# Cross-attention and expert block: attention on small float32 tiles, with one written-out order for the whole program

## What was changed

Every engine gets one order for all four batches, written out, in place of the loop; PSUM rings follow it. Scores are float32 products on tiles of 32 rows by 64 columns without key blocks and without splitting queries; sums and weighing are separate float32 products, and the attention comes out with channels on partitions, so its transposes go. Reciprocals of the sums are spread over partitions by a round trip through a scratch tensor in memory. The second normalisation moves behind the router product, with expert weights centred once. The last addition goes to ScalarE and GpSimd for three batches. The attention's low part is formed by VectorE, from SBUF.

```diff
-R_STEP = ["S0", "S1", "S2", "S3", "q2", "q3", "S4", "S5", "S6", "S7", "Q0", "W0", "W1", "Q1", "U0", "U1", "U2", "U3",
-          "W2", "W3"]
+RING_R = (
+    "K0 K1 K2 K3 Q00 Q01 S00 S01 S02 S03 Q02 Q03 V0 V1 S04 S05 S06 S07 Q10 Q11 S10 S11 S12 S13 Q12 Q13 "
...
-            def scores(b, p):
-                k = take(ring_r, b, f"S{p}")
-                c, i = p // 2, p % 2
-                passes(ps_r[k][:, :],
-                       three(kbd[:, c, i, :], kbd[:, KC + c, i, :], q_hi[:, c, :], q_lo[:, c, :])).then_inc(s_full, 1)
+            def scores(b, r):
+                pe.wait_ge(q_ok, ring_r.count(f"Q{b}{2 * r + 1}"))
+                out = [ps_r[take(f"S{b}{4 * r + i}")] for i in range(4)]
+                for j in range(2):
+                    c = 2 * r + j
+                    for i in range(4):
+                        rows_in = slice(HD * i, HD * (i + 1))
+                        mmi = pe.matmul(out[i][j * T:(j + 1) * T, :], k_sb[rows_in, c, b * T:(b + 1) * T],
+                                        q_sb[rows_in, c, :], start=True, stop=True)
+                        if j == 1 and i % 2 == 1:
+                            mmi.then_inc(s_full, 1)
+            def sums(b, g):
+                k = take_one(ring_v, f"s{b}{g}", v_free)
...
+                for n in range(NT):
+                    for i in range(4):
+                        mmi = pe.matmul(ps_v[k][HD * i:HD * (i + 1), 0:P],
+                                        sum_ones[:, n, :, :].rearrange("p a m -> p (a m)"),
+                                        probs[:, 4 * g + i, n * P:(n + 1) * P], start=n == 0, stop=n == NT - 1)
+                mmi.then_inc(v_full, 1)
+            def weigh(b, g):
+                bank = [ps_v[take_one(ring_v, f"v{b}{2 * g + j}", v_free)] for j in range(2)]
...
                 for i in range(4):
-                    p = 4 * g + i
-                    mmi = pe.matmul(ps_v[k][:, i * VW:(i + 1) * VW], probs[:, p, t * P:(t + 1) * P],
-                                    vbd[:, p, :], start=True, stop=True)
-                mmi.then_inc(v_full, 1)
+                    for j in range(2):
+                        rows_in = slice(T * j, T * (j + 1))
+                        mmi = pe.matmul(bank[j][HD * i:HD * (i + 1), :], v_sb[rows_in, b, g, HD * i:HD * (i + 1)],
+                                        probs[rows_in, 4 * g + i, :], start=True, stop=True)
+                        if i == 3:
+                            mmi.then_inc(v_full, 1)
-            def att_transpose(b, t):
-                pe.wait_ge(v_free, ring_v.count(b, f"v{t}1"))
-                transposes(b, f"c{t}", chunks(att, t))
...
+            def expert_means():
+                k = take_one(ring_v, "m0", v_free)
+                pe.wait_ge(average_ok, 1)
+                pe.wait_ge(ffn_in, 48)
+                passes(ps_v[k][:, 0:FW], [(average[:, :], dr_raw[:, c, :]) for c in range(KC)]).then_inc(v_full, 1)
+            def x1_transpose(b, t):
+                pe.wait_ge(x1_ok, NT * b + t + 1)
+                transposes(f"n{b}{t}", chunks(xs, NT * b + t))
@@ SyncE @@
+            def spread(b, g):
+                sp.wait_ge(v_free, ring_v.count(f"s{b}{g}"))
...
+                sp.dma_start(scratch[g, :, :], rz[:, g, :]).then_inc(rz_out, 16)
...
+                sp.wait_ge(rz_out, 16 * (2 * b + g + 1))
+                for i in range(4):
+                    of_head = scratch[g, HD * i:HD * i + 2 * NT, :].rearrange("(a r) m -> a (r m)", a=1)
+                    sp.dma_start(att[HD * i:HD * (i + 1), 2 * g:2 * g + 2, :].rearrange("p j n -> p (j n)"),
+                                 of_head.broadcast_to([HD, 2 * S])).then_inc(spread_ok, 16)
@@ ScalarE @@
+            def query_out(b, m):
+                act.wait_ge(mm_full, ring_r.count(f"Q{b}{m}", every=True))
+                act.activation(q_sb[:, m, :], ps_r[ring_r.bank(f"Q{b}{m}")][:, :], ACT.Identity,
+                               bias=bq_sb[:, m:m + 1]).then_inc(q_ok, 1)
+            def att_hi(b, c):
+                act.wait_ge(v_free, ring_v.count(f"v{b}{c}"))
+                act.copy(attt_hi[:, :, c, :], att[:, c, :].rearrange("p (t n) -> p t n", t=NT)).then_inc(attt_hi_ok, 1)
...
+            def take_up(b, t):
...
+                act.copy(up_out[:, t, :], ps_r[ring_r.bank(f"U{b}{t}")][:, :]).then_inc(u_free, 1)
...
-            def query_lo(part, bb, m):
-                dve.wait_ge(q_hi_ok, KC * bb + m + 1)
-                dve.scalar_tensor_tensor(q_lo[:, m, :], ps_r[ring_r.bank(part, CHUNK[m])][:, :], bq_sb[:, m:m + 1],
-                                         q_hi[:, m, :].bitcast(F32), ALU.add, ALU.subtract).then_inc(mm_free, 1)
@@ VectorE @@
+            def att_lo(b, c):
+                dve.wait_ge(attt_hi_ok, KC * b + c + 1)
+                dve.tensor_tensor(attt_lo[:, :, c, :], att[:, c, :].rearrange("p (t n) -> p t n", t=NT),
+                                   attt_hi[:, :, c, :].bitcast(F32), ALU.subtract).then_inc(attt_lo_ok, 1)
+            def product(b, c):
+                dve.wait_ge(spread_ok, 64 * (2 * b + c // 2 + 1))
+                dve.wait_ge(v_full, ring_v.count(f"v{b}{c}"))
+                dve.tensor_tensor(att[:, c, :], ps_v[ring_v.bank(f"v{b}{c}")][:, :], att[:, c, :], ALU.mult
+                                  ).then_inc(v_free, 1)
@@ GpSimd @@
+            def add_up(b, t):
+                pool.wait_ge(u_free, NT * b + t + 1)
+                xt = xs[:, NT * b + t, :]
+                pool.tensor_tensor(xt, up_out[:, t, :], xt, ALU.add).then_inc(out_ok, 1)
```

The start of the new TensorE order:

```diff
+            hs_transpose(0, 0)
+            hs_transpose(0, 1)
...
+            keys(0)
+            hs_transpose(0, 2)
+            hs_transpose(0, 3)
...
+            keys(1)
...
+            query(0, 0)
+            query(0, 1)
+            expert_means()
+            scores(0, 0)
+            query(0, 2)
+            query(0, 3)
```

More of the change, by code:

```diff
@@ L68, with __init__ @@
 class Ring:
-    def __init__(self, banks, order, before=(), apart="", last=()):
+    def __init__(self, banks, uses, apart={}):
         self.banks = banks
         self.apart = apart
[L78 to L116, removed]
+        self.all = uses.split()
@@ L127, in build @@
     NP = NH // 2
-    VW = 2 * HD + 2
     FW = EI + E
@@ L335, in _ @@
+            spread(2, 1)
+            spread(3, 0)
+            spread(3, 1)
+            store(0, 0)
+            store(0, 1)
+            store(0, 2)
+            store(0, 3)
+            store(1, 0)
+            store(1, 1)
+            store(1, 2)
+            store(1, 3)
+            store(2, 0)
+            store(2, 1)
+            store(2, 2)
+            store(2, 3)
+            store(3, 0)
+            store(3, 1)
+            store(3, 2)
+            store(3, 3)
             sp.wait_ge(stored, 16 * B * NT)
-        def rows(v, n):
-            return v.rearrange("(a h) -> a h", a=1).broadcast_to([n, H])
@@ L381, in query @@
                 passes(ps_r[k][:, :], pairs).then_inc(mm_full, 1)
-            def keys(m):
-                k = take(ring_r, BEFORE, f"K{m}")
-                passes(ps_r[k][:, 0:B * T], [(wk[:, c, m * P:(m + 1) * P], ctx_clean[:, c, :]) for c in range(KC)]
-                       ).then_inc(mm_full, 1)
-            def values(j):
-                k = take(ring_r, BEFORE, f"V{j}")
-                passes(ps_r[k][:, :], [(ctx_clean[:, c, j * P:(j + 1) * P], wv[:, c, :]) for c in range(KC)]
-                       ).then_inc(mm_full, 1)
@@ L410, in att_transpose, with keys @@
-            def att_transpose(b, t):
-                pe.wait_ge(v_free, ring_v.count(b, f"v{t}1"))
-                transposes(b, f"c{t}", chunks(att, t))
-            def project(b, t):
-                pe.wait_ge(t_free, ring_t.count(b, f"c{t}"))
-                k = take(ring_r, b, f"W{t}")
+            def keys(half):
+                for m in range(KC):
+                    bank = ps_r[ring_r.bank(f"K{m}")]
+                    chunks_in = (2 * half, 2 * half + 1)
+                    mmi = passes(bank[:, 0:B * T],
+                                 [(wk[:, c, m * P:(m + 1) * P], ctx_clean[:, c, :]) for c in chunks_in],
+                                 start=half == 0, stop=half == 1)
+                    if half == 1:
+                        mmi.then_inc(mm_full, 1)
@@ new lines, in values @@
+            def values(j):
+                k = take(f"V{j}")
+                pe.wait_ge(wv_in, 16)
+                passes(ps_r[k][:, :], [(ctx_clean[:, c, j * P:(j + 1) * P], wv_raw[:, c, :]) for c in range(KC)]
+                       ).then_inc(mm_full, 1)
+            def scores(b, r):
[9 more added lines that the diff above has]
+                            mmi.then_inc(s_full, 1)
@@ new lines, in down @@
+            def down(b, t):
+                if (b, t) == (0, 0):
+                    pe.wait_ge(ffn_hi_ok, 2)
+                    pe.wait_ge(ffn_lo_ok, 2)
+                k = take_one(ring_v, f"f{b}{t}", v_free)
+                pe.wait_ge(t_free, ring_t.count(f"n{b}{t}"))
```

(336 more changed lines are left out.)

1204 lines of the change are left out of this document (559 added, 645 removed), and 3 rows, old and new, of the table RING_R.

## The computation

```python
# x: 4 x 512 x 512; context: 4 x 64 x 512; 16 heads of 32; 8 experts of 16, top 2; float32
h = layernorm(x)
q, k, v = h @ Wq.T + bq, ctx @ Wk.T + bk, ctx @ Wv.T + bv          # split into 16 heads
s = clip(q k^T / sqrt(32), -50, 50); s = where(attend, s, -50)      # 512 x 64 for each head
p = softmax(s); p = p / (p.sum(-1) + 1e-8)
delta = clip(rs, 0, 0.3) * ((p @ v) @ Wo.T + bo)
x = x + layernorm(delta) * gamma + beta
n = layernorm(x)
w = softmax(n @ router.T); gate = w * top2_mask(w)
x = x + sum_e gate_e * (silu(n @ down_e.T) @ up_e.T)
```

## Where the time went without the edit

| What | Value |
|---|---|
| Median of the timed runs | 267.18 us |
| Span of the profiled execution | 270.2 us |
| TensorE (PE) busy | 236.5 us, 88% |
| VectorE (DVE) busy | 199.3 us, 74% |
| ScalarE (ACT) busy | 103.0 us, 38% |
| GpSimd (POOL) busy | 58.0 us, 21% |
| Chain that ended last | PE 55%, DVE 28%, DMA 5% |

### One profiled run, no edit

The page is one execution under the profiler, slowest core; times in us unless marked ns, Lnnn a source line. Parts: engine busy times, 40 slices in busy tenths (PEclk is TensorE's granted clock), DMA queues, the critical chain, the costliest instruction groups (busy, mean ns, idle before and its releaser), DMA issues.

```text
span 270.2 us, 3828 instructions
## 1 busy us (share of the span) xinstructions
PE 236.5 (88%) x1184; PEld 190.6 (71%) x1184; DVE 199.3 (74%) x522; ACT 103.0 (38%) x184; POOL 58.0 (21%) x100
## 2 busy tenths in 40 slices
PE   0239989979999999999999999999999899997283
PEld 0227846778776889888678888976788788875171
DVE  3597799263798798848988798399786461899954
ACT  2510365470502638651325596221536110204410
POOL 3800705024030320701020252010320000103200
PEclk9999999995999999999999999999999557999869
DMA  6939960000000000000030000004000000020204
GB/s 231 364 111 261 327 225 2 0 1 2 0 0 0 2 1 1 2 0 0 13 146 0 0 0 0 0 0 155 1 0 0 2 0 0 0 81 0 78 0 155
DMA packets 9298, 14.62 MB, mean 54 GB/s; under 512 B 1602, under 2 KB 2626, under 8 KB 9284
## 3 DMA queue, kind: packets, MB, share of 16 engines
q1 hardware_dynamic: 8256, 13.65, 14.4%
q10 hardware_dynamic: 1028, 0.80, 1.3%
HBM read 10.25 MB, written 4.19 MB: 53 GB/s over the span
## 4 chain that ended last, share of the span: by engine, by line
PE 55%; DVE 28%; DMA 5%; issue 4%; ACT 4%; ACTq 2%; SPq 0%; POOL 0%; DVEq 0%
PE ps_r L346 34%; PE ps_v L406 8%; PE ps_t L363 7%; PE ps_v L437 4%; DMA stage<-wq_t 3%; DVE ln_st L761 3%; DVE d_st L854 2%; DVE wv L863 2%; DVE attt_lo L775 2%; DVE xs L938 2%; DMA bv_bc<-bv 2%; DVE wq_hi L1026 1%; DVE wk L836 1%; DVE vbd_all L813 1%; PE ps_v L440 1%
## 5 line engine op out<-in xcount | busy, mean ns | idle before, releaser
L406 PE MATMUL ps_v<-dr_raw,stage 128*128 128x66 f32 x256 | 36.0, 300 | 2.9 <-ACT dr_raw L635 1.5
L406 PEld LDWEIGHTS ps_v<-dr_raw,stage 128*128 128x128 f32 x256 | 35.1, 218 | 3.9 <-ACT dr_raw L635 1.8
L346 PE MATMUL ps_r<-hst_hi,wq_hi 128*128 128x512 f32 x64 | 27.4, 428 | 1.5 <-DVE hst_lo L775 1.5
L566 ACT CAST attt_hi<-ps_t 128x512 fp32r<-128x512 f32 x32 | 17.7, 588 | 28.2 <-PE ps_t L363 27.7
L346 PE MATMUL ps_r<-wo_hi,attt_hi 128*128 128x512 f32 x64 | 27.9, 436 | 0.0
L1117 POOL TENSOR_TENSOR xs<-xs,beta_bc 128x512 f32<-128x512 f32 (+1 forms) x16 | 20.1, 1287 | 32.5 <-ACT wv L579 18.5
L590 ACT ACTIVATE q_hi<-ps_r,bq_sb 128x512 fp32r<-128x512 f32 x16 | 11.0, 688 | 41.4 <-PE ps_r L346 33.0
L346 PE MATMUL ps_r<-hst_lo,wq_hi 128*128 128x512 f32 x64 | 26.6, 416 | 0.0
L346 PE MATMUL ps_r<-hst_hi,wq_lo 128*128 128x512 f32 x64 | 26.4, 413 | 0.0
L346 PE MATMUL ps_r<-wo_lo,attt_hi 128*128 128x512 f32 x64 | 26.1, 408 | 0.0
L346 PE MATMUL ps_r<-wo_hi,attt_lo 128*128 128x512 f32 x64 | 26.0, 406 | 0.0
(11 more groups left out here) (115 smaller groups left out, 474.2 us busy)
## 6 DMA issues: line engine op xcount, KB each, us to landing
out<-xs SPq DMA_DIRECT2D x16, 256.0 KB, 2.1
xs<-x SPq DMA_DIRECT2D x1, 2048.0 KB, 12.7
xs<-x SPq DMA_DIRECT2D x2, 512.0 KB, 3.8
stage<-wq_t SPq DMA_DIRECT2D x1, 1024.0 KB, 8.7
wk<-wk_t SPq DMA_DIRECT2D x1, 1024.0 KB, 11.8
xs<-x SPq DMA_DIRECT2D x1, 1024.0 KB, 13.7
wv<-wv_t SPq DMA_DIRECT2D x1, 1024.0 KB, 5.4
stage<-wo_t SPq DMA_DIRECT2D x1, 1024.0 KB, 7.3
```

The source lines that it names most:

```text
L346: last = pe.matmul(dst, w, m, start=start and i == 0, stop=stop and i == n - 1)
L406: mmi = pe.matmul(ps_v[k][:, i * VW:(i + 1) * VW], probs[:, p, t * P:(t + 1) * P], vbd[:, p, :], start=True, stop=True)
L566: act.copy(dst, ps_t[ring_t.bank(part, use)][:, 0:c * P].rearrange("p (c n) -> p c n", c=c)).then_inc(done, 1)
```

## Forecast, written ahead of the run

TensorE was taken to bound the kernel: 71.5 us leave and 35 come, so its work falls by about 36 to 200 us; with 25 us idle that makes 225 us, range 209 to 243.

## On the chip

New time over old: 0.854, so faster.

The kernel after took 227.41 us (median of six runs, 227.1 to 228.51) beside 270.24 us for the kernel before on the same chip (six runs, 266.24 to 274.41): a ratio of 0.854, 95% interval 0.850 to 0.859. The forecast was 225 us, 209 to 243.

The account below looks back on a forecast made before the run.

Parts of the forecast that it names:

- TensorE sets the pace: Whole kernel: TensorE bounds it, busy 236.5 of 270.2 us, idling only at the ends.
- The work removed, 71.5 us: TensorE in the attention: weighing 36.0 us, half of the 128 transposes 9.9 and 96 score matmuls 25.6 leave.
- The work added, 35 us taken for the tiles: TensorE's small float32 products: scores 14, weighing 7, sums 7 us, 28 together; 35 with starts, weight loads and shape changes.
- Eight and four tiles at once: TensorE tiles on disjoint rows and columns overlap: eight for scores, eight for weighing, four for sums; 28 us, not 199.
- The way to no gain: Tiles overlap only in rows or columns: new products 85 us, TensorE up 14, time about 270; no separate chance given.
- TensorE idle falls to 25 us: Earlier keys, per-tile tail and centred router take a quarter of 34 us of TensorE idle, leaving 25.
- VectorE goes to about 172 us and does not bound: VectorE falls from 199 us, losing queries' low parts (12.0 us), three quarters of last additions and small scalar work.
- The reciprocals' trip through memory is covered by other batches: Softmax sums' reciprocals: their trip through memory is latency that other batches' work can cover; no size given.
- Keeping the attention's low part on VectorE: VectorE keeps forming the attention's low part, within its forecast of about 172 us; no separate size given.

## Looking back

### Why the time came out near the forecast, and which steps missed

The main cause: attention on small float32 tiles made TensorE's work lighter, and an order for the whole program, with a VectorE 30.5 us lighter, let that reach the end. TensorE's busy time fell from 236.5 to 190.2 us, the span from 270.2 to 226.8. By the group rows 71.5 us of work gave way to 26.2; but of the 46.3 us by which TensorE's busy time fell some 8 are a better granted clock, and some 4 a bias product read on 128 rows in place of 33 (both estimates). The forecast of 225 us beside a measured 227.41 us is in part luck, as the steps below show.

The runs show that neither half is enough as it was tried; the old operations were not run in the new order. With TensorE 31.8 us lighter in the old order, the old kernel fell by only 11.8 us. With TensorE as light as in the new kernel and VectorE 19 us lighter as well, it fell by 23.7 us, to 246.05 us. The new operations in one regular, untuned order took 284.50 us, slower than the old kernel beside them (272.15 us). The last 19 us between 246.05 and 227.41 us belong to the new order, the shorter chain (no transpose of the attention, no normalising pass before the router) and the 12 us by which VectorE is lighter still; how they divide was not separated.

- **TensorE sets the pace: right, but not alone.** With the sums' tiles one after another, 11.5 us more of TensorE busy time made 10.1 us more time.
- **The work removed, 71.5 us (weighing, scores, half of the transposes): read rightly from the rows, but worth less.** By the group rows 71.5 - 26.2 = 45.3 us should go, and 46.3 us went, but some 12 of these are not the attention's, by two estimates. TensorE worked 27.9 us at its lower clock level in the profiled execution before and 11.7 after (some 8 us), and the bias product, read on 128 rows in place of 33, made each of 16 tiles of the projection about 0.25 us shorter (some 4 us). A group's busy time also counts moments that overlap with the next group, and the 64 transposes that stayed cost 11.2 us instead of 9.9. The forecast held no term for the clock or for the bias product; they made up for what was overstated, which is luck.
- **The work added, 35 us taken for the tiles: mis-sized.** This is the term of the sum that was off most: it measured 26.2 us. I counted 128 score products where there are 64 (16 heads, 4 batches), and priced a sums product at a quarter of a wide one, 28 us in series, where the run with the tiles in series shows 19.7. TensorE fell to 190, not 200.
- **Eight and four tiles at once: right for the direction.** Eight score products took 1.12 us instead of 7.1, and the sums 8.6 us instead of 19.7, 2.3 times less, not four times. The way to no gain, overlap only in rows or only in columns, did not happen. Its 85 us of new products and 270 us of time were also built on the double count: with 64 score products the same prices give 71 us, as much as left.
- **TensorE idle falls to 25 us: wrong.** A quarter of 34 us was to go, and it rose to 36.6. The start gave 4.6 us, the end nothing, and the middle lost 7.6 us: it idled 12.3 us, of which 6.7 were waits for VectorE's low part of the residual. This miss of 12 us and the 10 us of TensorE work forecast too many cancelled. That is luck, and it made the forecast closer than its steps.
- **VectorE goes to about 172 us and does not bound: the size right, the conclusion wrong.** It measured 168.8. With 44 products that serve no purpose added to VectorE (30.5 us more busy time), the kernel took 242.87 us, 15.5 more, and TensorE's wait for the low part of the residual grew from 6.7 to 12.3 us. GpSimd's busy time grew by 6.7 us in that run too, so a part may be GpSimd's. A VectorE busy 74% of the span still ends TensorE's waits.
- **The reciprocals' trip through memory is covered by other batches: right in this order only.** In the written-out order VectorE waited 1.3 us for it; with the same operations in a regular order 20.6 us.
- **Keeping the attention's low part on VectorE** was counted as neutral work. With it formed on GpSimd the kernel took 236.14 us, 8.7 more, with GpSimd's operations in the one place tried: TensorE waited 11.3 us for it ahead of the projection.

### What to carry to other kernels

Price a saving on the busiest engine twice: by its busy time, and by how much of it the order can pass on; here TensorE work taken out of the old order brought little more than a third of its time (11.8 of 31.8 us), and work added to the new one cost nearly all of it (10.1 of 11.5 us). One is a removal and the other an addition; no run added work to the old order or took more from the new one, so the two shares are not a like-for-like comparison of orders. Compare granted clocks before counting a fall in busy time as saved work. When a change trades engine work for latency, it needs an order that fills that latency, and must be judged together with it. Count the products of a loop nest from its ranges before multiplying by a price: two errors that cancel look like a good forecast.

### What the hardware showed that was not expected

VectorE operations with two tensors from SBUF were held while GpSimd worked on SBUF. The low part's instructions (min/median/max ns) and the smallest gating ones:

```profile
L963 DVE TENSOR_TENSOR attt_lo<-wk,attt_hi x16: 658/693/1764, 53.4 to 182.1; 128x512 fp32r<-128x512 f32 x16
```

```profile
L1066 DVE SCALAR_TENSOR_TENSOR gate<-kept,lrec x8: 174/176/1182, 101.8 to 218.9; 128x16 f32<-128x16 f32 x8
```

The timeline near the end shows the long ones under GpSimd's last two additions:

```profile
217.51 2.51 POOL L1354 TENSOR_TENSOR xs<-up_out,xs 128x512 f32<-128x512 f32 x2 [1.04 <-ACT up_out L745]
...
217.73 1.11 DVE L1062 SCALAR_TENSOR_TENSOR kept<-rank,lexp 128x16 f32<-128x16 f32 x1
218.87 1.18 DVE L1066 SCALAR_TENSOR_TENSOR gate<-kept,lrec 128x16 f32<-128x16 f32 x1
```

Two operations of 0.18 us took 1.11 and 1.18 us, about 1.9 us too much on the chain that ends the program. The Trainium skill ("SBUF — State Buffer", section "🔬 SBUF: two separate sides") says that the port pair of VectorE and GpSimd is an exclusive lock, also for a VectorE operation with two SBUF inputs against a GpSimd one that reads SBUF. The rows agree: 174 ns free, over 1,100 ns behind a GpSimd addition. The attention's 16 low parts took 14.2 us, where 16 at their median would take 11.1. No run moved those additions away, so what this costs in all is open.

The granted clock did not follow TensorE's busy share. The regular order got 0.87 with TensorE busy 75% of the span, and the kernel after 0.96 at 84%; but the kernel before got only 0.94 at 88%. In the kernel before, TensorE was busy 18.76 us of the 19.7 us before 209.7 us, at the full level, with pauses of 0.52 and 0.59 us near its end; then the clock was at its lower level for 17.1 us, with TensorE busy 16.29 of them. What sets the level these runs do not show.
